# A 16-bit integer quantisation path, a reordered opening, and the column term from the second tile of a block

**Profile.** One profiled execution on the slowest core, in us unless ns is written; L12 is line 12 of the kernel. 1 busy time (PEld: TensorE's weight loads), 2 busy tenths in 40 slices (PEclk: granted clock), 3 DMA queues, 4 the chain that ended last, 5 costly groups with the idle time before them and its releaser, 6 DMA issues.

```text
span 1121.1 us, 12189 instructions
## 1 busy us (share of the span) xinstructions
PE 1012.9 (90%) x4727; PEld 476.7 (43%) x4727; DVE 586.6 (52%) x794; ACT 311.1 (28%) x265; POOL 161.7 (14%) x187
## 2 busy tenths in 40 slices
PE   1566789969989999999999899979999999999996
PEld 1423334425444444444444344435554444444443
DVE  6575558887855456546524678587826005014010
ACT  3564373042203114214131455232203003003000
POOL 1000110010111301401510001020111302102200
PEclk9987999989999999999999899989999999999998
DMA  8955746266764624544699846266665115104001
GB/s 371 315 166 172 300 178 241 113 179 132 177 190 155 221 95 163 170 182 140 187 344 218 308 151 225 75 172 135 119 176 183 71 38 189 46 37 150 9 28 37
DMA packets 132712, 183.80 MB, mean 164 GB/s; under 512 B 104384, under 2 KB 104384, under 8 KB 120128
## 3 DMA queue, kind: packets, MB, share of 16 engines
q1 hardware_dynamic: 119040, 126.64, 38.2%
q0 software_dynamic: 12480, 52.44, 13.0%
q10 hardware_dynamic: 1152, 4.19, 0.9%
HBM read 128.72 MB, written 29.36 MB: 141 GB/s over the span
## 4 chain that ended last, share of the span: by engine, by line
PE 54%; DVE 16%; DMA 11%; ACT 7%; issue 7%; SPq 3%; POOL 2%; DVEq 0%; POOLq 0%; ACTq 0%
PE psum L1084 12%; PE psum L1085 12%; PE psum L1086 12%; PE psum L943 12%; DMA stage<-in_w 3%; DMA xn<-in_x 2%; PE psum L1107 2%; DMA bias_sb<-in_bias 2%; POOL x L586 2%; DVE ring L1340 2%; ACT x L850 1%; DVE stats L1245 1%; DMA lhs<-hl 1%; DVE x L1353 1%; ACT ring L708 1%
## 5 line engine op out<-in xcount | busy, mean ns | idle before, releaser
L1084 PE MATMUL psum<-ring,lhs 128*128 128x512 f16 x1024 | 389.7, 381 | 22.2 <-DMA lhs<-hl 17.9
L1085 PE MATMUL psum<-ring,lhs 128*128 128x512 f16 x1024 | 389.6, 380 | 0.0
L1086 PE MATMUL psum<-ring,lhs 128*128 128x512 f16 x1024 | 389.5, 380 | 0.0
L943 PE MATMUL psum<-ring,lhs 128*128 128x512 bf16 x1024 | 237.4, 389 | 4.2 <-DMA lhs<-hl 4.2
L1084 PEld LDWEIGHTS psum<-ring,lhs 128*128 128x128 f16 x1024 | 100.5, 98 | 145.7 <-issue 21.7
L943 PEld LDWEIGHTS psum<-ring,lhs 128*128 128x128 bf16 x1024 | 102.4, 100 | 133.0 <-issue 12.5
L1086 PEld LDWEIGHTS psum<-ring,lhs 128*128 128x128 f16 x1024 | 100.5, 98 | 121.9 <-issue 1.9
L1085 PEld LDWEIGHTS psum<-ring,lhs 128*128 128x128 f16 x1024 | 100.4, 98 | 120.2 <-issue 1.6
L1390 DVE SCALAR_TENSOR_TENSOR x<-psum,sc,x 128x512 f32<-128x512 f32 (+1 forms) x64 | 45.3, 746 | 170.3 <-PE psum L1096 169.4
L708 ACT ACTIVATE ring<-stage,sc 128x2048 f16<-128x2048 f32 x32 | 63.6, 1999 | 206.5 <-PE psum L1086 158.6
L1340 DVE SCALAR_TENSOR_TENSOR ring<-stage,sc,ring 128x2048 f16<-128x2048 f32 x32 | 76.9, 2415 | 77.5 <-ACT ring L708 77.2
(11 more groups left out here) (141 smaller groups left out, 701.9 us busy)
## 6 DMA issues: line engine op xcount, KB each, us to landing
stage<-in_w SPq DMA_DIRECT2D x38, 1024.0 KB, 6.6
stage<-in_ctx_in SPq DMA_DIRECT2D x28, 1024.0 KB, 5.4
out<-x POOLq DMA_DIRECT2D x64, 256.0 KB, 3.4
x<-in_x POOLq DMA_DIRECT2D x8, 1024.0 KB, 12.8
xn<-in_x POOLq DMA_DIRECT2D x8, 1024.0 KB, 7.0
x<-in_x POOLq DMA_DIRECT2D x4, 2048.0 KB, 13.2
lhs<-in_lora_a SPq DMA_DIRECT2D x4, 1024.0 KB, 9.9
lhs<-in_lora_b SPq DMA_DIRECT2D x4, 1024.0 KB, 6.6
```

Source lines behind the costliest of these rows:

```text
L943: last = pe.matmul(psum[:, t, :], lhs_q[:, k, t * P:(t + 1) * P], ring_q[:, g, j % 2, u, :], start=(k == 0), stop=False)
L1084: pe.matmul(psum[:, t, :], hi, ring[:, g, 0, u, :], start=(kk == 0), stop=False)
L1085: pe.matmul(psum[:, t, :], hi, ring[:, g, 1, u, :], start=False, stop=False)
L1086: last = pe.matmul(psum[:, t, :], lo, ring[:, g, 0, u, :], start=False, stop=False)
```

**Starting point.**

| what | value |
|---|---|
| median of 3 runs | 1121.87 us (1121.29 to 1122.05) |
| the profiled execution | 1122.65 us, span 1121.1 us |
| TensorE matmul busy | 1012.9 us, 90% |
| VectorE busy | 586.6 us, 52% |
| ScalarE busy | 311.1 us, 28% |
| GpSimd busy | 161.7 us, 14% |
| mean granted TensorE clock | 0.973 |

**Task.**

```python
def fake_quant(x, scale, zp):            # in the attention-like layer
    q = jnp.clip(jnp.round(x / scale + zp), 0.0, 255.0)
    return (q - zp) * scale

def xattn(x1, x2, ...):
    return jnp.matmul(fake_quant(x1, ...), fake_quant(x2, ...))

def ffn(x, gate, kernel, bias, lora_A, lora_B, lora_A_shared, lora_B_shared):
    base_out = jnp.matmul(x, kernel) + bias
    A_eff = jnp.einsum('bn,nri->bri', gate, lora_A)
    B_eff = jnp.einsum('bn,nor->bor', gate, lora_B)
    # delta = B_eff (A_eff x) + lora_B_shared (lora_A_shared x)
    return base_out + delta

x = x + xattn(_layernorm(x), ctx_4096, ...)
x = x + ffn(_layernorm(x), ...)
```

**Modification.** ScalarE now writes the scaled and rectified values straight as 16-bit integers (the conversion rounds), for the context directly into the ring, and one VectorE instruction on them clips above, takes 127 off and writes bf16 in the same place. The rows of x are turned from VectorE's result, and the row sums are a separate ScalarE pass whose result nobody waits for until the row terms. The inverse root of the opening's layer norm moves from ScalarE to GpSimd as a power, and all eight loads of x are issued first. The LoRA A table, its gating matmuls and their evictions move from ahead of block 0 to behind it, all evicted by ScalarE, and its slots and banks are laid out anew. The column sum of block 0 is turned into its term ahead of the last row sums. In the blocks 1 to 3 of each batch the column term is added from the second tile on, not from the fourth; in block 0 it stays. The two extra buffers of block 0 in batch 1 are gone: all its groups go through the staging buffers, each released by ScalarE's pass, and ScalarE waits for the ring's slot.

```diff
+        lb_slot = la_slot
+        q_slots = [v[:, h * D // 2:(h + 1) * D // 2].bitcast(BF16) for v in (hl32, xn[:, :]) for h in range(2)]
+        q_ints = [v.bitcast(I16) for v in q_slots]
+        spare_q = [ap_st[:, h * D // 2:(h + 1) * D // 2].bitcast(BF16) for h in range(2)]
...
-                sp.wait_ge(q_rows, t + 1)
-                sp.dma_start_transpose(lhs_q[:, :, t * P:(t + 1) * P], hl_q[:, t % 2, :]).then_inc(turned[t % 2], 16)
+                sp.wait_ge(rounded, t + 1)
+                sp.dma_start_transpose(lhs_q[:, :, t * P:(t + 1) * P], q_slots[t % 4]).then_inc(q_turned[t], 16)
...
+                sp.wait_ge(pa_full, (c + 1) * KC)
...
             sp.wait_ge(x_in[1], 16)
-            load_ctx(0, 0, [0])
-            load_lora_a(0)
-            load_ctx(0, 0, [1])
-            load_head(0, 2)
-            load_lora_a(1)
-            load_head(0, 3)
+            load_ctx(0, 0, [0, 1])
             turn_q(0)
             turn_q(1)
-            load_lora_a(2)
-            sp.dma_start(ash(0), lora_as).then_inc(sh_in, 16)
+            load_ctx(0, 0, [2])
             turn_q(2)
             turn_q(3)
+            load_ctx(0, 0, [3])
+            load_lora_a(0)
+            load_lora_a(1)
+            turn_q(4)
+            load_lora_a(2)
+            turn_q(5)
             load_lora_a(3)
-            turn_q(4)
-            turn_q(5)
-            load_ctx(0, 1, [0, 1])
+            sp.dma_start(ash(0), lora_as).then_inc(sh_in, 16)
             turn_q(6)
             turn_q(7)
+            load_ctx(0, 1, [0, 1])
             load_lora_b(0)
+            load_ctx(0, 1, [2])
             load_lora_b(1)
-            load_ctx(0, 1, [2, 3])
+            load_ctx(0, 1, [3])
             load_lora_b(2)
             load_lora_b(3)
...
                 for g in range(NG):
-                    load(i0 + g, ctx_v[b][bass.ds(j, 1), g].rearrange("a p u n -> p (a u) n"), reg + g - 1)
+                    sp.wait_ge(act_conv, j * NG + (act1(b, 0, g) - 1))
+                    h = grp1(b, 0, g) % 2
+                    sp.dma_start(stage[:, h, :, :], ctx_v[b][bass.ds(j, 1), g].rearrange("a p u n -> p (a u) n")).then_inc(
+                        stage_in[h], 16)
...
-                sp.wait_ge(converted, index(j) - 1)
+                if isinstance(j, int) and j == 0 and g < 2:
+                    sp.wait_ge(act_conv, act1(b, NBLK - 1, g + 2) + 1)
+                else:
+                    sp.wait_ge(converted, index(j) - 1)
...
                     load_ctx(b, 0, [0, 1])
-                    sp.wait_ge(q_rows, (b + 1) * TILES)
-                    load_head(b, 2)
-                    for t in range(2):
-                        sp.wait_ge(turned[t], turns1(b, t) - 16)
-                    load_head(b, 3)
-                    for t in range(TILES):
+                    for t in range(5):
                         turn_next(b, t)
+                    load_ctx(b, 0, [2])
+                    turn_next(b, 5)
+                    load_ctx(b, 0, [3])
+                    turn_next(b, 6)
+                    turn_next(b, 7)
+                    load_ctx(b, 1, [0, 1])
                     load_gates(b)
-                    with sp.Fori(1, NBLK) as j:
-                        ctx_block(b, j, grp1(b, 0, 0), j * NG + (grp1(b, 0, 0) - 2))
+                    load_ctx(b, 1, [2, 3])
+                    with sp.Fori(2, NBLK) as j:
+                        ctx_block(b, j)
...
-            for t in range(2):
+            for t in range(TILES):
                 pool.dma_start(x2[:, t, :], x_tile[0, t]).then_inc(x_in[t], 16)
+            pool.memset(NEG_HALF, -0.5).then_inc(pats, 1)
+            pool.wait_ge(pats, 1)
+
+            def root_pair(p):
+                pool.wait_ge(pair_var, p + 1)
+                pool.tensor_tensor(ROOT2, VEPS2, NEG_HALF, ALU.pow).then_inc(pair_root, 1)
+
+            root_pair(0)
...
+            root_pair(2)
+            root_pair(3)
...
+                    for c in range(NBLK):
+                        store_a_part(c)
...
-                act.activation(q_buf(t), x2[:, t, :], ACT.Relu, bias=tile_col(SHIFT1, t),
+                if t >= 4:
+
+                    act.wait_ge(q_rows, t - 3)
+                    act.wait_ge(q_turned[t - 4], 16)
+                act.activation(q_ints[t % 4], x2[:, t, :], ACT.Relu, bias=tile_col(SHIFT1, t),
...
+            def sum_rows(t):
                 act.wait_ge(rounded, t + 1)
                 if t >= 2:
-                    act.wait_ge(turned[t % 2], turns1(0, t - 2))
-                act.activation(hl_q[:, t % 2, :], q_buf(t), ACT.Identity, bias=ROUND_BACK,
+                    act.wait_ge(q_rows, t - 1)
+                act.activation(spare_q[t % 2], q_slots[t % 4], ACT.Identity,
                                accum_out=RSUM[:, t:t + 1]).then_inc(q_rows, 1)
...
+            def conv_ctx(b, j, g, n_in):
+                i = grp1(b, j, g)
                 act.wait_ge(stage_in[i % 2], n_in)
-                s = stage[:, i % 2, :, :]
-                act.activation(s, s, ACT.Relu, bias=Z2, scale=IS2).then_inc(act_conv, 1)
-
-            def conv_head(b, g):
-                act.wait_ge(head_in[g - 2], 16 * (b + 1))
-                v = head_buf(b, g)
-                act.activation(v, v, ACT.Relu, bias=Z2, scale=IS2).then_inc(head_act, 1)
+                if b or j >= 2:
+                    act.wait_ge(*ctx_freed(b, j, g))
+                act.activation(ring_i[:, g, j % 2, :, :], stage[:, i % 2, :, :], ACT.Relu, bias=Z2, scale=IS2).then_inc(act_conv, 1)
...
+            def ctx_freed(b, j, g):
+                if j >= 2:
+                    return x_freed(b, j - 2, g)
+                if g < NG - 1:
+                    return ring_free, ring_uses(b - 1, 1, NBLK - 1) + g + 1
+                return base_done, TILES * blk2(b, 0)
...
+                if k == 0:
+                    act.wait_ge(q_rows, TILES)
+                if k % KC == 0 and c >= 2:
                     act.wait_ge(ag_dram[c % 2], 16)
...
             act.wait_ge(consts, 1)
-            root_pair(0)
             relu_rows(0)
             relu_rows(1)
             ctx_block(0, 0, [0])
-            root_pair(1)
-            ident_rows(0)
-            ident_rows(1)
             relu_rows(2)
             relu_rows(3)
             ctx_block(0, 0, [1])
-            ident_rows(2)
-            ident_rows(3)
-            conv_head(0, 2)
-            conv_head(0, 3)
-            root_pair(2)
+            sum_rows(0)
+            ctx_block(0, 0, [2])
             relu_rows(4)
+            sum_rows(1)
             relu_rows(5)
-            ident_rows(4)
-            ident_rows(5)
-            root_pair(3)
+            ctx_block(0, 0, [3])
+            sum_rows(2)
+            sum_rows(3)
             relu_rows(6)
             relu_rows(7)
-            ident_rows(6)
-            ident_rows(7)
+            sum_rows(4)
+            sum_rows(5)
             for b in range(NBATCH):
                 def column(j):
...
-                act.wait_ge(rows_ready, b + 1)
                 if b == 0:
+                    act.wait_ge(gmat_in, 1)
+                    column(0)
+                    sum_rows(6)
+                    sum_rows(7)
+                    act.wait_ge(rows_ready, b + 1)
+                    row_terms(0, 1)
                     ctx_block(b, 1, [0, 1])
-                    row_terms(0, 1)
-                    column(0)
+                    for k in range(2 * KC):
+                        a_eff_out(k)
                     ctx_block(b, 1, [2])
...
                         quantise_next(b + 1, t, t % 2, turns1(b + 1, t % 2) - 32)
-                    ctx_block(b + 1, 0, [0, 1])
-                    conv_head(b + 1, 2)
-                    conv_head(b + 1, 3)
+                    ctx_block(b + 1, 0)
...
-                    pe.wait_ge(turned[t % 2], turns1(b, t))
+                    if b:
+                        pe.wait_ge(turned[t % 2], turns1(b, t))
+                    else:
+                        pe.wait_ge(q_turned[t], 16)
                 bank_free(blk(b, 0, j), t)
                 if b == 0 and j == 1:
-                    pe.wait_ge(pa_act if t < 4 else be_out, KC + t + 1 if t < 4 else t + 1)
+                    pe.wait_ge(be_out, t + 1)
...
                 for kk in range(KC):
-                    bank = kk + (4 if c < 2 else 0)
-                    if c == 1:
-                        pe.wait_ge(pa_dve, kk + 1)
-                    elif c == 2:
-                        pe.wait_ge(evicted, kk + 1)
-                    elif c == 3:
-                        pe.wait_ge(pa_act, kk + 1)
+                    bank = (c * KC + kk) % TILES
+                    if c < 2:
+                        pe.wait_ge(evicted, bank + 1)
+                    else:
+                        pe.wait_ge(pa_act, (c - 2) * KC + kk + 1)
...
+                pe.wait_ge(pa_act, 2 * KC + n + 1)
...
-                a_effective(0)
-                a_effective(1)
...
-                a_effective(2)
-                a_effective(3)
```

(144 more changed lines are left out.)

110 lines of the change are left out of this document (29 added, 81 removed).

**Outcome.** Faster: a run takes 2.4% less time than it did.

| | median of the timed runs | ratio to before (95% interval) |
|---|---|---|
| before | 1121.96 us (1121.29 to 1122.08) | |
| changed kernel | 1095.07 us (1093.7 to 1096.89) | 0.9763 (0.9746 to 0.9779) |

A forecast was written before the change was run, and what follows sets the result against it. TensorE was taken to bound the kernel, busy for 90% of the span, so only its waits and clock could pay. Terms: -20 + 7 - 10 - 4 - 4 = -31 us, giving 1091 us, range 1072 to 1110 us.

The forecast's parts named there:

- the opening with its LoRA work: Batch 0's opening, LoRA work moved behind block 0: -20 - 12 + 7 + 5 = -20 us net.
- The wait of 19.5 us for the first column term: Block 0: TensorE's wait of 19.54 us should go almost wholly, its steps no longer queued behind other work; -20 us.
- The first product starts 12 us earlier: Opening: with two loads ahead of the first transposes and no third pass, first product near 32 us; -12 us.
- The LoRA work moved behind block 0: Behind block 0: about 7 us of matmuls move onto the path, perhaps 5 us of waiting for ScalarE's evictions.
- The earlier column term costs 7 us: Block 1 of batch 0: term asked two tiles earlier, so its wait of 4.57 us grows by about 7 us.
- It wins 5 us in the last block of each batch: Last blocks: evictions, statistics and the second layer's rows come sooner; 5 us for each batch, -10 in all.
- a net win of 3 us for the earlier term: Column term from the second tile: +7 us in block 1 of batch 0, -10 us in the last blocks.
- Batch 1's start gives 4 us: Start of batch 1: with integers straight into the ring, most of 4.5 us goes; -4 us.
- A clock that falls less often: TensorE's clock: falling less often gives back about 4 us.
- The way to a slower kernel: Stuck transposes, LoRA evictions, earlier column wait, stalled batch 1: near 1130 us; slower by over 0.2% given 0.07.

**Why the prediction was right.**

The prediction was 1091 us, with 1072 to 1110; the changed kernel took 1095.07 us against 1121.96. The main cause is the order of the work in the opening of batch 0, above all that of the first column term: block 0 ends at 74.4 us in place of 107.1. With the term put back behind the last row sums, two context groups and the row terms, the kernel took 1120.33 us (1113.28 to 1121.87), and block 0 ended at 98.0 us; with the term alone moved forward in the kernel before, 1111.72 against 1122.4 us, and block 0 ended at 95.2 us. Nothing else that was tried alone came to as much. The inverse root on GpSimd, the LoRA work behind block 0 and batch 1 without extra buffers were not tried alone.

That the total came within 4 us is partly luck, as the misses cancel. By the stretches of the two traces the opening with its LoRA work won 23.1 us where 20 were forecast, and the start of batch 1 7.3 where 4 were; block 1 lost 9.0 where 7 were forecast, the last blocks won 7.6 where 10 were, and the 4 us for the clock are inside these stretches.

- **The wait of 19.5 us for the first column term goes.** Right, and shown both ways. ScalarE's part is a pass of 0.67 us that could have run when the sum was done, at about 70 us; it ran at 91.6 us, behind 17 us of ScalarE's other work and short waits for VectorE. In the changed kernel it runs at 59.6 us and TensorE does not wait for it.
- **The first product starts 12 us earlier, near 32 us.** Right: 32.08 us in place of 44.81. The first transposes wait until the loads ahead of them in their queue are through. With 2 MB of LoRA loads put ahead of them again, their issue took 16.02 us in place of 11.07 and the first product started at 36.83 us, though VectorE had the rows ready as early as before that edit. This agrees with a rate of 420 GB/s (2.1 MB in 4.95 us), which is also what the DMA engines moved in the kernel before from 20 to 34 us. The kernel before had 4 MB more ahead than the changed one; at that rate they are about 10 of the 12.7 us, by an estimate, and the rest was not tried.
- **The LoRA work moved behind block 0 costs 7 us of matmuls and 5 us of waiting.** Its sum of 12 was 2.5 too much, and it is the waiting that was too large: the stretch behind block 0 grew from 22.3 to 31.9 us. 7.15 us are matmuls (14.40 in place of 7.25), the wait is 2.08 us for ScalarE's evictions where it was 1.22 us for VectorE's, and 1.3 us come from the LoRA B matmuls (15.53 in place of 14.19). So the opening with this work won 23.1 us, where the sum had 20.
- **The earlier column term costs 7 us in block 1 of batch 0.** The block lost 9.0 us, of which the term is only a part. With the term asked from the fourth tile in that block alone, the block was 5.8 us shorter and the kernel took 1091.37 us (1090.31 to 1094.34), 3.7 less, with ranges that overlap (1093.7 to 1096.89). The other part the prediction did not have: the column sum itself waits 10.06 us in place of 4.77 for the last evictions of the LoRA B table, which stand behind that table's stores. The matmuls ahead came 23 us sooner, the evictions of the table 18 us (116.28 in place of 134.14), so part of the lead was lost in the chain that ends in those stores; which link of it grew was not tried.
- **It wins 5 us in the last block of each batch.** This step missed in its parts: 7.0 us in batch 1, 0.6 in batch 0 (blocks 2 and 3 together). The second layer's wait for its rows falls to 1.3 us in both batches, from 9.7 and 8.2. In batch 0 it is paid for ahead: VectorE's half of the column term, 0.76 us, stands behind its weight maxima, which wait for a load, and TensorE waits 4.71 us for it and runs the next tile mostly at the lower clock (granted 0.57), 6.16 us in place of 3.62. Asked for one tile later, the term would still have come late by about 1.3 us (4.71 less the 3.45 us of a tile), by an estimate. With the term from the fourth tile in all blocks the kernel took 1094.68 us, no different from 1095.07; the wait for the rows was back in both batches. The prediction had a net win of 3 us for the earlier term; it is nothing that these runs can tell from zero.
- **Batch 1's start gives 4 us, by integers written straight into the ring.** The first layer of batch 1 became 7.3 us shorter. The wait for its first column term, 4.50 us, is gone, and with it the lower clock behind it (granted 0.74 from 628 to 641 us before, 1.00 from 600 to 640 us now). By the trace the cause is rather the order of loads: before, the first context group of block 1 was issued at 618.8 us behind eight transposes and two LoRA loads, ScalarE converted it at 628.7 us and took the column sum only then; now it is issued at 601.5 us. How much of that the direct writing makes possible is open: this was read and not tried alone.
- **A clock that falls less often gives 4 us.** The mean granted clock rose from 0.973 to 0.981, and the busy time of the same matmuls fell from 1012.9 to 1002.6 us. The gain is of the right sign, but it sits inside the stretches above and was not measured by itself.
- **The shorter path of VectorE had no term of its own.** It has a value: with two more integer passes of VectorE for each conversion, so that it costs 2.1 us in place of 0.69 (two float passes of the kernel before cost 2.45), the kernel took 1104.58 us, 9.5 more. The fourth context group was then 5.56 us late for block 0. Block 0's early end needs both: the order of the column term, and a VectorE that has the groups ready. This would be why the effects of single undone parts add up to more than the gain (25.3, 9.5 and, with the LoRA loads ahead again, 6.7 us, against 26.9).

The way to a slower kernel, 1130 us by stuck transposes, the LoRA evictions, the earlier term and a stalled batch 1, came true in part: the LoRA work and block 1 lost 18.5 us (9.5 and 9.0), against 32.7 won before them. The first transposes were not stuck, and batch 1 did not stall.

VectorE's conversion from int16 to bf16 takes 0.69 us for 2048 columns, its float32 passes 1.22 and 1.23. The Trainium skill's page "VectorE: DVE Perf Modes", section "The perf-mode tier table", has 693 ns for a `tensor_scalar` on 2048 bf16 elements and 1227 ns on float32. The trace agrees, with 693 ns for the conversion and 1227 ns for the float32 pass that writes bf16, in the median; and it shows that int16 in and bf16 out take the bf16 time.

**What to carry to other kernels.**

Look in a profile for short instructions that release the bounding engine and stand, on their own engine, behind other work or a wait that they do not need: here a column term that takes 0.67 us of ScalarE and 0.76 of VectorE held up TensorE for 19.5 us. Its place was worth 10.7 us when moved in the kernel before and 25.3 in the changed one, where VectorE's shorter path was worth 9.5. Asking for a result earlier, as the column term from the second tile on, pays only where it is ready; look up for each block what stands ahead of it on the engine that makes it. The first DMA transposes of this kernel came through only when the loads ahead in their queue had (2 MB more ahead, 4.95 us more), so what the first transposes do not need goes behind them.

**What the runs showed of the hardware that was not expected.**

- The issue of the first two transposes occupied the queue for 16.12 us with six loads ahead of them in the kernel before, 11.07 us with two, 16.02 us with four. One later transpose took 8.36 us behind three loads and 3.25 behind one. The loads behind the first two in the same queue were issued only then (the third context group at 31.69 us in the changed kernel, 36.67 with the LoRA loads ahead).
- ScalarE writes 16-bit integers at the price of float32: 2.09 us for 2048 columns in either case. GpSimd's power on two columns took 0.69 to 1.19 us.
- A wait of TensorE costs more than itself. In the changed kernel the 16 matmuls behind a wait of 4.71 us took 6.16 us at a granted clock of 0.57, those behind 8.93 us 4.87 at 0.73, and those without a wait 3.62. Between these two the longer wait had the smaller cost behind it.
